# Another order of the first loads and of the weights' preparation, and products of constants on TensorE in the first phases

## The edit

The loads are issued in another order: ScalarE's queue now carries decay and Wi first, then A, Wg, Bm, Wo; on SyncE's queue the matrices of the feed-forward are interleaved with the tiles of x and ctx, and bo and the first two residual tiles go ahead of w_down. bo has a semaphore of its own. One of the six sums of the weights moves from ScalarE to VectorE, and the slots of sums, means, rounding, clamping and casts are moved. The split of A moves to an earlier slot. In tile 0's phase ScalarE does the first tanh ahead of two other operations. TensorE gets products of constants (a new function, keep_up) whose result nobody reads: 8 ahead of the phases, and others in the slots of the feed-forward products of tiles that don't exist (-1 to -5) and behind three products of tile 0. 512 columns is HALF, 256 is DIM.

```diff
--- before.py
+++ after.py
@@ -40,14 +40,15 @@
 MAGIC_16 = MAGIC + F16_BITS
 
 
-SUM_AT = {(-1, 4): 0, (-1, 6): 1, (0, 0): 2, (0, 2): 3, (0, 5): 4, (0, 6): 5}
-TOTAL_AT = {(0, 0): 0, (0, 3): 1, (0, 7): 2}
-CAST_AT = {(0, 4): 0, (0, 7): 1, (1, 0): 2, (1, 2): 3, (1, 4): 4, (2, 2): 5}
+SUM_AT = {(0, 0): 0, (0, 1): 2, (0, 2): 3, (0, 4): 4, (0, 6): 5}
+SUM_ON_VECTOR_AT = {(0, 0): 1}
+TOTAL_AT = {(0, 1): 0, (0, 4): 1, (0, 7): 2}
+CAST_AT = {(1, 0): 0, (1, 1): 1, (1, 2): 2, (1, 6): 3, (2, 1): 4, (2, 6): 5}
 WEIGHTS_AT = {
-    (0, 1): (("mean", 0),), (0, 2): (("inverse", 0), ("round", 0)), (0, 3): (("clamp", 0), ("round", 1)),
-    (0, 4): (("clamp", 1), ("mean", 1)), (0, 5): (("inverse", 1),), (0, 6): (("round", 2), ("clamp", 2)),
-    (0, 7): (("round", 3),), (1, 0): (("clamp", 3), ("mean", 2)), (1, 1): (("inverse", 2), ("round", 4)),
-    (1, 3): (("clamp", 4),), (1, 6): (("round", 5),), (1, 7): (("clamp", 5),),
+    (0, 2): (("mean", 0), ("inverse", 0)), (0, 3): (("round", 0),), (0, 4): (("clamp", 0),),
+    (0, 5): (("mean", 1), ("round", 1)), (0, 6): (("clamp", 1), ("inverse", 1)), (0, 7): (("round", 2),),
+    (1, 0): (("clamp", 2),), (1, 1): (("round", 3),), (1, 3): (("mean", 2),), (1, 5): (("clamp", 3), ("inverse", 2)),
+    (1, 6): (("round", 4),), (1, 7): (("clamp", 4),), (2, 0): (("round", 5),), (2, 2): (("clamp", 5),),
 }
 FIRST_PHASE, END_PHASE = -3, TILES + 5
 
@@ -153,7 +154,7 @@
 
 
         attn_w = sems("attn_w", 5)
-        decay_loaded, small_w = sem("decay_loaded"), sem("small_w")
+        decay_loaded, small_w, bo_loaded = sem("decay_loaded"), sem("small_w"), sem("bo_loaded")
         ffn_w = sems("ffn_w", 3)
         x_loaded, ctx_loaded, res_loaded = (sems(n, RING) for n in ("x_loaded", "ctx_loaded", "res_loaded"))
         stored = sems("stored", 2)
@@ -164,9 +165,10 @@
                              "a_high_done", "a_part_done"))
         z_unit_done, z_inverse_done, z_limit_done, bg_halved = (
             sem(n) for n in ("z_unit_done", "z_inverse_done", "z_limit_done", "bg_halved"))
-        w_summed, w_totalled, w_joined, w_meaned, w_scaled, w_rounded, w_clamped, w_ready = (
-            sem(n) for n in ("w_summed", "w_totalled", "w_joined", "w_meaned", "w_scaled", "w_rounded",
+        w_totalled, w_joined, w_meaned, w_scaled, w_rounded, w_clamped, w_ready = (
+            sem(n) for n in ("w_totalled", "w_joined", "w_meaned", "w_scaled", "w_rounded",
                              "w_clamped", "w_ready"))
+        w_summed = sems("w_summed", 3)
         squared, carried, scanned = sem("squared"), sem("carried"), sem("scanned")
         stats_done, mv_done, var_done, rstd_done = (
             sems(n, 2) for n in ("stats_done", "mv_done", "var_done", "rstd_done"))
@@ -265,17 +267,16 @@
                 sp.dma_start_transpose(hq_t[tile % 2][:, :, :], hq[:, :]).then_inc(hq_t_done, 16)
 
             load_front(0)
-            sp.dma_start(decay_sb[:, :], decay).then_inc(decay_loaded, 16)
-            sp.dma_start(wi_sb[:, :, :].rearrange("p k n -> p (k n)"), wi).then_inc(attn_w[0], 16)
-            load_front(1)
             sp.dma_start(bi_sb[:, :], bi).then_inc(small_w, 16)
             sp.dma_start(bg_sb[:, :], bg).then_inc(small_w, 16)
-            sp.dma_start(bo_sb[:, :], bo.to_broadcast([P, DIM])).then_inc(small_w, 16)
+            load_front(1)
+            sp.dma_start(w_f32[0][:, :], w_gate).then_inc(ffn_w[0], 16)
             load_front(2)
-            for m, src in enumerate((w_gate, w_up, w_down)):
-                sp.dma_start(w_f32[m][:, :], src).then_inc(ffn_w[m], 16)
+            sp.dma_start(w_f32[1][:, :], w_up).then_inc(ffn_w[1], 16)
+            sp.dma_start(bo_sb[:, :], bo.to_broadcast([P, DIM])).then_inc(bo_loaded, 16)
             load_residual(0)
             load_residual(1)
+            sp.dma_start(w_f32[2][:, :], w_down).then_inc(ffn_w[2], 16)
             for p in range(-8, TILES + 1):
                 load_residual(p + 6 if p + 6 > 1 else -1)
                 load_front(p + 8 if p + 8 > 2 else -1)
@@ -325,7 +326,7 @@
                     return
                 after_load(pool, res_loaded, tile)
                 if tile == 0:
-                    pool.wait_ge(small_w, 48)
+                    pool.wait_ge(bo_loaded, 16)
                 r = x_res[tile % RING]
                 nc.gpsimd.tensor_tensor(r[:, :], r[:, :], bo_sb[:, :], ALU.add).then_inc(bo_added, 1)
 
@@ -381,7 +382,7 @@
                 if not active(tile):
                     return
                 if tile == 0:
-                    act.wait_ge(small_w, 48)
+                    act.wait_ge(small_w, 32)
                     nc.scalar.activation(bg_half[:, :], bg_sb[:, :], ACT.Copy, scale=0.5).then_inc(bg_halved, 1)
                 after(act, wi_done, tile)
                 after(act, cand_done, tile - 1)
@@ -470,10 +471,12 @@
             def sum_weights(piece):
                 m, half = piece // 2, piece % 2
                 act.wait_ge(ffn_w[m], 16)
-                if piece:
-                    act.wait_ge(w_summed, piece)
+                if m and not half:
+                    act.wait_ge(w_summed[m - 1], 2)
+                if half:
+                    act.wait_ge(w_summed[m], 1)
                 nc.scalar.activation(abs_junk[:, :], w_half(w_f32, m, half), ACT.Abs,
-                                     accum_out=w_abs_sum[:, piece:piece + 1]).then_inc(w_summed, 1)
+                                     accum_out=w_abs_sum[:, piece:piece + 1]).then_inc(w_summed[m], 1)
 
             def cast_weights(piece):
                 act.wait_ge(w_clamped, piece + 1)
@@ -481,7 +484,7 @@
                                      bias=-MAGIC).then_inc(w_ready, 1)
 
             def prepare(tile, s):
-                if (tile, s) == (-1, 5):
+                if (tile, s) == (-1, 3):
                     act.wait_ge(a_unit_done, 1)
                     nc.scalar.activation(a_part[0][:, :, :], a_sb[:, :, :], ACT.Copy,
                                          scale=a_unit[:, 0:1]).then_inc(a_high_done, 1)
@@ -492,10 +495,17 @@
                 if (tile, s) in CAST_AT:
                     cast_weights(CAST_AT[tile, s])
 
+            def load_square(n, dst, src):
+                act.dma_start(dst[:, :, :].rearrange("p k n -> p (k n)"), src).then_inc(attn_w[n], 16)
+
+            act.dma_start(decay_sb[:, :], decay).then_inc(decay_loaded, 16)
+            load_square(0, wi_sb, wi)
             act.wait_ge(pool_const, 1)
             nc.scalar.activation(abs_junk[:, 0:1], ones[:, 0:1], ACT.Silu)
-            for n, (dst, src) in enumerate(((wg_sb, wg), (bm_sb, bm), (a_sb, a), (wo_sb, wo)), start=1):
-                act.dma_start(dst[:, :, :].rearrange("p k n -> p (k n)"), src).then_inc(attn_w[n], 16)
+            load_square(2, a_sb, a)
+            load_square(1, wg_sb, wg)
+            load_square(3, bm_sb, bm)
+            load_square(4, wo_sb, wo)
             for p in range(FIRST_PHASE, END_PHASE):
                 h_rounded(p - 4)
                 new_state(p - 1, 2)
@@ -517,9 +527,12 @@
                 new_state(p - 1, 7)
                 prepare(p - 1, 7)
                 seed(p)
+                if p == 0:
+                    new_state(p, 0)
                 square(p + 2)
                 input(p + 1)
-                new_state(p, 0)
+                if p != 0:
+                    new_state(p, 0)
                 prepare(p, 0)
                 silu_half(p - 2, 0)
                 new_state(p, 1)
@@ -542,7 +555,7 @@
 
             def find_units():
 
-                dve.wait_ge(attn_w[3], 16)
+                dve.wait_ge(attn_w[2], 16)
                 nc.vector.tensor_reduce(a_max[:, :], a_sb[:, :, :].rearrange("p k n -> p (k n)"), AX.X, ALU.max,
                                         apply_absolute_value=True).then_inc(a_max_done, 1)
                 dve.wait_ge(ident_done, 1)
@@ -583,6 +596,12 @@
                     a_unit[:, 0:1], a_part[0][:, :, :].rearrange("p k n -> p (k n)"), ALU.mult,
                     ALU.subtract).then_inc(a_part_done, 1)
 
+            def sum_on_vector(piece):
+                m, half = piece // 2, piece % 2
+                dve.wait_ge(ffn_w[m], 16)
+                nc.vector.tensor_reduce(w_abs_sum[:, piece:piece + 1], w_half(w_f32, m, half), AX.X, ALU.add,
+                                        apply_absolute_value=True).then_inc(w_summed[m], 1)
+
             def prepare_weights(what, n):
                 m, w = n // 2, w_half(w_f32, n // 2, n % 2) if what in ("round", "clamp") else None
                 if what == "mean":
@@ -607,8 +626,10 @@
                     find_units()
                 if (tile, s) == (-1, 1):
                     make_units()
-                if (tile, s) == (0, 0):
+                if (tile, s) == (-1, 5):
                     split_a()
+                if (tile, s) in SUM_ON_VECTOR_AT:
+                    sum_on_vector(SUM_ON_VECTOR_AT[tile, s])
                 for what, n in WEIGHTS_AT.get((tile, s), ()):
```

(22 more changed lines are left out.)

## What the kernel has to compute

```python
def step(carry, xs):                       # 256 steps, one after the other
    r, state = carry
    qt, kt, vt = xs                        # q = layernorm(x); k = v = ctx
    r = decay * r + kt * vt
    inp = (qt * r).reshape(B, D) @ Wi.T + bi
    gate = sigmoid(inp @ Wg.T + bg)
    state = tanh((gate * state + (1 - gate) * inp) @ A.T + inp @ Bm.T)
    return (r, state), state @ Wo.T + bo

x = x + scan(step)                         # 16 x 256 x 256
# feed-forward, HIDDEN = 256, INNER = 1024
scale = 1 / clip(mean(abs(w)), 1e-5)       # per matrix
wq = clip(round(w * scale), -1, 1) / scale
y = layernorm(x)
x = x + bitlinear(silu(bitlinear(y, w_gate)) * bitlinear(y, w_up), w_down)   # rows of y and h quantized to 8 bits
```

## Baseline

| | before |
|---|---|
| time, median of 3 runs | 410.33 us (409.65 to 411.07) |
| the profiled execution's own time | 409.97 us |
| its span in the profile | 408.0 us |
| TensorE products busy | 367.5 us, 90% |
| VectorE / ScalarE / GpSimd busy | 342.9 / 260.5 / 208.6 us |
| mean granted TensorE clock | 0.95 |

### Profiler output for the unedited kernel

One profiled execution on the slowest core, in us unless ns is written; L12 is line 12 of the kernel. 1 busy time (PEld: TensorE's weight loads), 2 busy tenths in 40 slices (PEclk: granted clock), 3 DMA queues, 4 the chain that ended last, 5 costly groups with the idle time before them and its releaser, 6 DMA issues.

```text
span 408.0 us, 16498 instructions
## 1 busy us (share of the span) xinstructions
PE 367.5 (90%) x5790; PEld 331.4 (81%) x5880; DVE 342.9 (84%) x1316; ACT 260.5 (64%) x694; POOL 208.6 (51%) x681
## 2 busy tenths in 40 slices
PE   1488999999999999999999999999999999998833
PEld 1477888889899999999898999999999998986412
DVE  4256779899999999999999999999999999988681
ACT  2436557676666776677767766667666776665532
POOL 2135566555555655555565655556555555644200
PEclk9957699999999999999999999999999999999695
DMA  8900112224242334343323232234333422103222
GB/s 261 369 27 2 40 42 63 59 64 74 52 74 72 81 80 80 81 80 79 81 58 82 57 86 59 67 75 81 80 80 81 80 55 50 39 26 37 54 52 64
DMA packets 54035, 30.83 MB, mean 76 GB/s; under 512 B 36417, under 2 KB 52929, under 8 KB 53569
## 3 DMA queue, kind: packets, MB, share of 16 engines
q1 hardware_dynamic: 53376, 28.72, 29.6%
q10 hardware_dynamic: 576, 1.05, 0.8%
HBM read 17.17 MB, written 4.19 MB: 52 GB/s over the span
## 4 chain that ended last, share of the span: by engine, by line
PE 78%; issue 7%; DVE 5%; ACT 3%; POOL 3%; DMA 2%; SPq 1%; another core or an unknown queue 0%; POOLq 0%; DVEq 0%; ACTq 0%
PE z_bank L869 26%; PE z_bank L919 15%; PE front L899 7%; PE down_bank L1003 7%; PE front L912 6%; PE z_bank L953 6%; PE u_bank L989 5%; PE g_bank L989 3%; PE front L964 2%; DMA bo_sb<-bo 1%; POOL kept_lo L232 1%; ACT state L377 1%; PE g_bank L974 1%; ACT silu L452 1%; DMA hq_t<-hq 1%
## 5 line engine op out<-in xcount | busy, mean ns | idle before, releaser
L224 POOL TENSOR_TENSOR kept<-state,scaled_gate 128x32 f32<-128x32 f32 x223 | 58.2, 261 | 124.0 <-ACT state L377 122.9
L377 ACT ACTIVATE state<-z_bank 128x32 f32<-128x32 f32 x256 | 50.6, 198 | 99.1 <-PE z_bank L869 94.8
L869 PEld LDWEIGHTS z_bank<-kept_hi,a_part 128*128 128x128 f16 x2040 | 84.3, 97 | 23.7 <-DVE kept_hi L620 8.8
L869 PE MATMUL z_bank<-kept_hi,a_part 128*128 128x16 f16 x2040 | 89.8, 170 | 5.3 <-DVE kept_hi L620 2.9
L869 PE MATMUL z_bank<-kept_lo,a_part 128*128 128x16 f16 x2040 | 90.8, 171 | 2.6 <-DVE kept_lo L232 1.0
L869 PEld LDWEIGHTS z_bank<-kept_lo,a_part 128*128 128x128 f16 x2040 | 69.0, 96 | 9.2 <-POOL kept_lo L232 1.9
L232 POOL TENSOR_TENSOR kept_lo<-kept,kept_hi 128x32 f16<-128x32 f32 x223 | 57.8, 259 | 26.9 <-DVE kept_hi L620 13.5
L620 DVE TENSOR_TENSOR kept_hi<-state,scaled_gate 128x32 f16<-128x32 f32 x255 | 49.2, 193 | 21.4 <-ACT state L377 18.3
L1003 PE MATMUL down_bank<-w_q,hq_t 128*128 128x256 bf16 x256 | 58.4, 282 | 8.4 <-DVE x_out L810 5.4
L452 ACT ACTIVATE silu<-g_bank,gu_step 128x512 f32<-128x512 f32 x64 | 44.0, 688 | 16.7 <-remote 12.8
L753 DVE TENSOR_TENSOR h<-silu,u_bank 128x256 f32<-128x256 f32 x128 | 53.0, 416 | 0.8 <-ACT h_round L460 0.6
(11 more groups left out here) (90 smaller groups left out, 693.1 us busy)
## 6 DMA issues: line engine op xcount, KB each, us to landing
x_in<-x SPq DMA_DIRECT2D x32, 128.0 KB, 2.3
ctx_in<-ctx_t SPq DMA_DIRECT2D x32, 128.0 KB, 2.5
x_res<-x SPq DMA_DIRECT2D x32, 128.0 KB, 2.3
out<-x_out SPq DMA_DIRECT2D x32, 128.0 KB, 1.7
w_f<-w_gate SPq DMA_DIRECT2D x1, 1024.0 KB, 7.0
w_f<-w_up SPq DMA_DIRECT2D x1, 1024.0 KB, 9.0
w_f<-w_down SPq DMA_DIRECT2D x1, 1024.0 KB, 11.1
hq_t<-hq SPq DMA_TRANSPOSE x32, 3.3
```

What stands on the lines that cost most here:

```text
L224: ops.tensor_tensor(kept[:, :, :], state_before(eng, tile, s), scaled_gate[tile % 2][:, :, s, :], ALU.mult).then_inc(kept_done[s], 1)
L377: nc.scalar.activation(state[tile % 2][:, :, s, :], z[tile % 2][:, :, s, :], ACT.Tanh, scale=z_scale).then_inc(state_done[s], 1)
L869: last = nc.tensor.matmul(z[tile % 2][:, n, s, :], a_part[part][:, k, n * P:(n + 1) * P], kept_part[:, k, :], start=False, stop=True, skip ...
```

## A guess before measuring

The prediction took the first 55 us as what the change affects, with the phases after it repeating at one pace. Its terms, 2.7 us (loads) and 4.8 us (clock), sum to 7.5 us, giving 402.8 us, range 399 to 408.

## On the chip

Change in run time: -1.0%.

| | before | after |
|---|---|---|
| time, median | 410.2 us (409.65 to 411.07) | 405.66 us (405.41 to 406.87) |
| ratio, 95% interval | | 0.990 (0.9876 to 0.9923) |
| the profiled execution's own time | 409.97 us | 405.41 us |
| its span | 408.0 us | 403.3 us |
| TensorE products busy | 367.5 us | 370.6 us |

What follows compares the result with a forecast made beforehand.

Steps and rivals of the forecast that it cites:

- only the first 55 us change: Opening of the kernel: the change acts there; later phases repeat at one pace, so its gain reaches the end unchanged.
- the load: Before GpSimd's bias addition to the first residual tile: moving w_down behind the residual shortens the wait by about 2.7 us.
- The sum: Whole kernel: 2.7 us from the loads plus 4.8 us from the clock, 7.5 us of gain.
- the 4.8 us for a clock held high: Tiles 0 and 1: constant products hold TensorE's clock high, so the tiles approach the 10.55 us pace; 4.8 us counted.
- at most 7.6 us: Tiles 0 and 1: the most a high clock could gain, 5.2 + 2.4 us, if both approach the 10.55 us pace.

## Review

### Why the time fell by 4.5 us and not by 7.5 us

**The cause.** (A seed is ScalarE's operation that opens a tile's eight recurrent steps; a tile's time is that from its seed to the next. Seeds, tile times and clocks of a stretch are of one profiled execution per kernel; other times are medians.) The gain comes from two small moves, and neither is the clock. First, the 1 MB load of w_down went behind the first residual tiles. GpSimd's bias addition waits for one of them, and tile 0 waits for what GpSimd does next. With only this load moved the kernel before took 407.8 us instead of 409.73 us. Second, at step 3 VectorE, which forms the low part of the kept state itself there, now does so ahead of the weights' rounding or clamping in that slot. With only this moved it took 407.99 us instead of 409.76 us. Both together, and tile 0's first tanh two operations earlier, gave 405.39 us: 4.4 us of gain, where the whole change has 4.5 us. In the profiled executions the fourth seed came 5.05 us earlier with the three moves and 5.10 us earlier with the whole change. The tanh's own share was not measured alone; the sum of the other two is 3.7 us and the interval of the three is 3.4 to 5.9 us. Tile 0 took 14.49 us with all three and 14.63 us with step 3's move alone, so in these traces the tanh's part in it is small.

**Right: the place and the direction.** The prediction said that only the first 55 us change and that their gain reaches the end. The fourth seed came 5.1 us earlier and the end 4.7 us. (The change reaches a little further, to 58 us: tile 2 is 1.0 us longer.)

**Right: the load, with its size somewhat too large.** 2.7 us were forecast from 1.05 MB at 381 GB/s. GpSimd's bias addition did start 2.7 us earlier in the changed kernel. Moved alone, the load brought the first seed 2.2 us and the end 1.9 us forward. (The bias addition ends later than the prediction read: the 0.07 us in its row is only the chain's share, and the operation runs from 18.43 to 19.15 us. The sum doesn't use this.)

**Wrong: the 4.8 us for a clock held high.** The prediction took the long tiles 0 and 1 for slow products, because TensorE was granted half its clock there, and let the constants bring back 4.8 of at most 7.6 us; no row gave that share. The clock was held: from 30 to 50 us it was full in all four profiled executions with the constants, and in one of the six without them (0.67 to 0.84 in the others). But this was worth nothing that shows at the end. With the constants alone added to the kernel before, tiles 0 and 1 became 1.86 us shorter, the first seed came 1.59 us later (0.77 us of that with a load that landed later), and the fourth seed 0.10 us earlier. That execution took 408.93 us; the median was 410.7 us, 1.0 us more than before. The changed kernel without the constants took 406.72 us, and without them and without the new slots of the weights 405.73 us, as with all (405.66 us). Three reasons show in the traces:

1. The constants don't fill the wait that they were to bridge. They run out at 14.16 us, TensorE then stands still for 4.0 us until tile 1 is normalized, and behind this the granted clock falls to the lower of its two levels, 1.2 of 2.4 GHz (0.82 from 18 to 20 us, 0.50 from 20 to 22 us). So part of the products ahead of tile 0's seed run at half speed as before, now with constants between them; in the kernel before with the constants alone, 0.85 us of constants stood in that chain. From the end of TensorE's wait to tile 0's seed it took 3.27 to 4.27 us in the four profiled executions with constants and 2.78 to 3.45 us in the six without.

2. The recurrent steps are a ring over four engines, and in tiles 0 to 2 the weights' preparation stands in it. In the kernel before, the chain of waits shows it at step 3 of tile 0: between the high part of the kept state and the low part on VectorE lie a clamp and a rounding.

```profile
29.34 0.19 DVE kept_hi L620
29.54 0.06 DVE w_f L603
29.59 0.46 issue
30.05 0.75 DVE w_f L600
30.80 0.11 DVE kept L224
...
30.94 0.20 DVE kept_lo L232
```

These two operations on the weights (L603, L600) hold the low part back by 1.26 us here, from 29.54 to 30.80 us. A faster TensorE cannot shorten that; the move of one line did: with it, the time between the tanh ahead of this step and the one behind it fell from 2.50 to 1.47 us. The prediction named the preparation only as a reason to count 4.8 of the 7.6 us, and passed over this line of the diff.

3. The rest of the preparation slows GpSimd. In the timeline of the changed kernel, first VectorE (start, us), then GpSimd:

```profile
31.01 0.74 DVE L622 TENSOR_SCALAR w_f<-w_f 128x1024 f32<-128x1024 f32 x1
```

```profile
30.95 0.26 POOL L226 TENSOR_TENSOR kept<-state,scaled_gate 128x32 f32<-128x32 f32 x1 [0.92 <-ACT state L378]
31.29 0.57 POOL L234 TENSOR_TENSOR kept_lo<-kept,kept_hi 128x32 f16<-128x32 f32 x1
```

GpSimd's subtraction takes 0.25 us when it is alone. Here it starts 0.28 us into VectorE's clamp, takes 0.57 us and ends at 31.86 us, behind the clamp's end at 31.75 us; TensorE's products with its result start at 31.91 us. Nine of its nineteen executions between 20 and 57 us take 0.48 to 0.58 us, each beside a rounding or clamp; beside VectorE's statistics of a row (at 38.32 us) it takes 0.25 us. This step then takes 1.64 us, against 1.31 us in the later tiles. The new slots only spread such steps: 12 roundings and clamps remain, more of them in tiles 1 and 2. So tile 1, at full clock, took 12.86 us (12.99 before at 0.66 to 0.68 of the clock), and tile 2 grew from 10.55 to 11.57 us. With roundings and clamps on 64 of 1024 columns, so most of this work left out, and all else as changed, tile 1 took 11.28 us, tile 2 10.85 us and the kernel 403.03 us.

The Trainium skill, "SBUF — State Buffer", section "Who interferes with whom", says that VectorE in a mode that uses two ports and GpSimd exclude each other for a whole instruction, that tensor_scalar can enter such a mode, and that a tensor_reduce never contends on this chip. The trace agrees where it can be seen: beside a tensor_scalar of 0.74 us GpSimd's operation took 0.57 us, and beside VectorE's tensor_reduce of 1.21 us (from 21.28 us) GpSimd's product at 22.18 us took 0.25 us.

**Luck in the number.** The measured 405.66 us lies in the stated range of 399 to 408 us, but not by the sum's two terms alone: the 4.8 us of the clock did not come, and 1.8 us of a move that the sum doesn't contain did. With the load's 2.7 us alone the prediction would have said 407.6 us, inside the range as well.

**What stays open.** The constants and the new slots together take tile 0 from 14.50 to 12.65 us and lose it in tiles 1 and 2 (plus 0.58 and 1.02 us). What is left of that, and any effect of theirs up to 1 us, lies within the spread of the runs. How much of what tiles 1 and 2 lose is the port itself and how much VectorE's own queue was not separated: cutting the operations short takes both away. A run's mean clock over the whole span goes with its time: without the constants the changed kernel took from 404.59 us at 0.972 to 407.37 us at 0.956. With the constants no run of the changed kernels was below 0.964, and without them they ranged from 0.944 to 0.972; still the medians with them (405.66 us, and 406.21 us with the old slots) are no better as a group than those without (406.72 and 405.73 us).

### What to carry to other kernels

Before a stretch is filled with work to hold TensorE's clock, look in the chain of waits which engine's operation each step waits for: where a ring of engines sets the pace, a full clock gives little (here 1.9 us in two tiles, nearly all lost to a later start). Within an engine's order, put the operation that another engine waits for ahead of preparation that has slack; one such line was worth as much here (1.8 us) as a 1 MB transfer taken out of the way of a needed tile (1.9 us). And when a diff has many parts, cost the small changes of order too: one of them carried 1.8 of the 4.5 us.

### What the runs showed of the hardware

A rounding or clamp of 128x1024 f32 on VectorE (0.75 us) more than doubled GpSimd's 128x32 subtraction beside it, from 0.25 to 0.57 us. In the changed kernel TensorE was busy with constants and products up to 14.16 us and then stood still for 4.0 us; behind this its granted clock was 0.82 from 18 to 20 us and 0.50, the lower of its two levels, from 20 to 22 us. With products of constants in the empty slots it was full from 30 to 50 us in four of four profiled executions, without them in one of six.
